# Latent attention on one core: the denominators on 64 partitions, and a transposed output into the out projection

## What was changed

The values lie in pairs of heads with 64 columns of ones between them, so that a value matmul takes 64 columns of values and 64 of ones: 128 rows come out, 64 of weighted values and 64 that all hold the sums. VectorE takes the reciprocal of the 64 rows of sums and multiplies, and writes the result transposed into OT, from which the high and low parts are made directly. The copies to OU, the turns of the sums (`turn_sums`) and the turns before the projection (`turn_out`) are gone. `norm_out`, `split_out`, `high_out`, `add_out` and `project_out` stand at other steps, and the mask of the context maxima is added in place in PSUM.

```diff
-    V = sb("V", [P, 2, NK, H0, E0 + 2])
+    V = sb("V", [P, 2, NK, H0 // 2, 3 * E0])
...
+    rden = sb("rden", [P, CH])
+    OT = sb("OT", [P, 2, KD, S])
+    OS = {x: sb(f"OS_{x}", [P, KD, 2 * P], F32R) for x in ("hi", "lo")}
...
+    def rows_of(h):
+        return (slice(0, E0), slice(E0, P)) if h % 2 == 0 else (slice(E0, P), slice(0, E0))
...
-            pool.memset(V[:, :, :, :, E0:E0 + 1], 1.0).then_inc(s["init"], 1)
+            pool.memset(V[:, :, :, :, E0:2 * E0], 1.0).then_inc(s["init"], 1)
...
             def context_max(v, r):
-                dve.tensor_tensor(mxc[:], cv, k.mask[:, b:b + 1, :].broadcast_to([P, TC, C]), ALU.add)\
-                    .then_inc(s["cm"], 1)
-                dve.wait_ge(s["cm"], 2 * v + r + 1)
-                link(dve.tensor_reduce(m0[:, r * TC:(r + 1) * TC], mxc[:], AX.X, ALU.max, negate=True))
+                link(dve.tensor_tensor(cv, cv, k.mask[:, b:b + 1, :].broadcast_to([P, TC, C]), ALU.add))
+                dve.tensor_reduce(m0[:, r * TC:(r + 1) * TC], cv, AX.X, ALU.max, negate=True).then_inc(s["cm"], 1)
...
             def norm_out(g):
-                dve.wait_ge(s["ot"], g + 1)
-                ov = bank[2 + q][:, 0:TC * 66].rearrange("p (t e) -> p t e", e=66)
-                link(dve.reciprocal(rden[:].unsqueeze(2), ov[:, :, E0:E0 + 1]))
-                dve.tensor_tensor(O[:, b % 2, q * TC:(q + 1) * TC, h * E0:(h + 1) * E0], ov[:, :, 0:E0],
-                                  rden[:].unsqueeze(2).broadcast_to([P, TC, E0]), ALU.mult).then_inc(s["on"], 1)
+                kept, sums = rows_of(h)
+                dve.wait_ge(s["av"], NK * (g + 1))
+                link(dve.reciprocal(rden[kept, :], bank[2 + q][sums, :]))
+                dve.tensor_tensor(OT[kept, b % 2, h // 2, q * CH:(q + 1) * CH], bank[2 + q][kept, :], rden[kept, :],
+                                  ALU.mult).then_inc(s["on"], 1)
...
-                    if st == 4 and u:
+                    if st == 3 and u:
                         norm_out(2 * u - 1)
-                    if st == 13:
+                    if st == 12:
                         norm_out(2 * u)
...
             def keep_v(pr):
-                    act.activation(V[:, b % 2, 1 + 2 * p:3 + 2 * p, :, 0:E0],
-                                   src[:].rearrange("p (t h e) -> p t h e", t=2, e=E0), ACT.Copy).then_inc(s["vk"], 1)
...
+                for t, n in enumerate(tiles_of(pr)):
+                    r, kt = (P, 1 + n % NK) if n % NK != CTX else (C, 0)
+                    for pair in range(H0 // 2):
+                        o = t * D + pair * 2 * E0
+                        i = act.activation(V[0:r, b % 2, kt, pair, :].rearrange("p (g e) -> p g e", e=E0)[:, ::2, :],
+                                           src[0:r, o:o + 2 * E0].rearrange("p (g e) -> p g e", e=E0), ACT.Copy)
...
             def weigh(m):
-                pe.matmul(bank[2 + q][0:E0 + 1, :], V[0:r, b % 2, kt, h, 0:E0 + 1], PR[0:r, m % 4, :],
+                e = h % 2 * E0
+                pe.matmul(bank[2 + q][:], V[0:r, b % 2, kt, h // 2, e:e + P], PR[0:r, m % 4, :],
                           start=kt == 0, stop=kt == NK - 1).then_inc(s["av"], 1)
...
-                if st == 4 and u:
-                    turn_sums(2 * u - 1)
-                if st == 13:
-                    turn_sums(2 * u)
...
-                    if st == 15:
-                        turn_out(r)
-                    if st == 17:
-                        project_out(r)
-            last = 4 * B - 4
-            turn_out(last)
-            turn_sums(2 * NU - 1)
-            project_out(last)
-            turn_out(last + 1)
-            project_out(last + 1)
-            turn_out(last + 2)
+                if r is not None and st == 15:
+                    project_out(r)
+                if v == NU and st in (16, 17):
+                    project_out(last + st - 16)
             project_out(last + 2)
-            turn_out(last + 3)
             project_out(last + 3)
```

More of the change, by code:

```diff
@@ L323, in latent_attention @@
     KB = sb("KB", [P, 2, NKEY], F32R)
-    mxc = sb("mxc", [P, TC, C])
     m0 = sb("m0", [P, TB])
@@ L329, in latent_attention @@
     PR = sb("PR", [P, 4, CH])
[L330 to L335, removed]
+    rden = sb("rden", [P, CH])
+    OT = sb("OT", [P, 2, KD, S])
+    OS = {x: sb(f"OS_{x}", [P, KD, 2 * P], F32R) for x in ("hi", "lo")}
+    names = ("z zt lnf ls pj pv qk vk ssr rn qn tc th tl cc cm cs cd mn rt rk rd sc ex av on oh ol yo xa bo "
              "dve init").split()
@@ L343, in latent_attention @@
     LAG = 3
+    last = 4 * B - 4
     CTX = TB
@@ L378, in out_pair_bank @@
     def out_pair_bank(r):
-        return {4 * B - 4: 6, 4 * B - 3: 7, 4 * B - 1: 3}.get(r, 2)
+        return {4 * B - 4: 6, 4 * B - 3: 7, 4 * B - 2: 0, 4 * B - 1: 1}.get(r, 2)
+    def rows_of(h):
+        return (slice(0, E0), slice(E0, P)) if h % 2 == 0 else (slice(E0, P), slice(0, E0))
     with nc.Block() as block:
@@ L503, in less_max @@
                 n = 2 * v + half
+                dve.wait_ge(s["cm"], 2 * v + half + 1)
                 dve.wait_ge(s["cd"], TB * v + (half + 1) * TC)
@@ L512, in norm_out @@
                 b, h = divmod(u, H0)
-                dve.wait_ge(s["ot"], g + 1)
-                ov = bank[2 + q][:, 0:TC * 66].rearrange("p (t e) -> p t e", e=66)
-                link(dve.reciprocal(rden[:].unsqueeze(2), ov[:, :, E0:E0 + 1]))
-                dve.tensor_tensor(O[:, b % 2, q * TC:(q + 1) * TC, h * E0:(h + 1) * E0], ov[:, :, 0:E0],
-                                  rden[:].unsqueeze(2).broadcast_to([P, TC, E0]), ALU.mult).then_inc(s["on"], 1)
+                kept, sums = rows_of(h)
[3 more added lines that the diff above has]
+                                  ALU.mult).then_inc(s["on"], 1)
             def split_out(r):
                 dve.wait_ge(s["oh"], r + 1)
-                dve.tensor_tensor(OS["lo"][:].rearrange("p t k q -> p (t k q)"), bank[out_pair_bank(r)][:],
-                                  f32(OS["hi"][:]).rearrange("p t k q -> p (t k q)"), ALU.subtract).then_inc(s["ol"], 1)
+                b, i = divmod(r, 4)
+                dve.tensor_tensor(OS["lo"][:], OT[:, b % 2, :, i * 2 * P:(i + 1) * 2 * P], f32(OS["hi"][:]), ALU.subtract)\
+                    .then_inc(s["ol"], 1)
             def add_out(r):
@@ L589, in _ @@
                     r = out_pair_at(u)
[L590 to L594, removed]
-            last = 4 * B - 4
-            split_out(last)
-            add_out(last - 1)
+                    if r is not None:
+                        if st == 10:
+                            split_out(r)
+                        if st == 17:
+                            add_out(r)
+                    if v == NU and st in (15, 16):
+                        split_out(last + st - 15)
             norm_out(2 * NU - 1)
+            split_out(last + 2)
             add_out(last)
-            split_out(last + 1)
             add_out(last + 1)
-            split_out(last + 2)
+            split_out(last + 3)
             add_out(last + 2)
-            split_out(last + 3)
             add_out(last + 3)
@@ L640, in keep_v @@
                 src = bank[turn_bank(pr)]
-                if len(tiles_of(pr)) == 2:
-                    act.activation(V[:, b % 2, 1 + 2 * p:3 + 2 * p, :, 0:E0],
-                                   src[:].rearrange("p (t h e) -> p t h e", t=2, e=E0), ACT.Copy).then_inc(s["vk"], 1)
-                else:
-                    act.activation(V[0:C, b % 2, 0, :, 0:E0], src[0:C, 0:D].rearrange("p (h e) -> p h e", e=E0),
-                                   ACT.Copy).then_inc(s["vk"], 1)
+                for t, n in enumerate(tiles_of(pr)):
[4 more added lines that the diff above has]
+                                           src[0:r, o:o + 2 * E0].rearrange("p (g e) -> p g e", e=E0), ACT.Copy)
+                i.then_inc(s["vk"], 1)
             def high_turned(v, c):
@@ L679, in weights @@
                 act.activation(PR[0:r, m % 4, :], bank[4 + m % 2][0:r, :], ACT.Exp, **bias).then_inc(s["ex"], 1)
[L681 to L685, removed]
             def high_out(r):
-                act.wait_ge(s["o2"], r + 1)
+                b, i = divmod(r, 4)
+                act.wait_ge(s["on"], NQ * H0 * (b + 1) - (1 if i < 2 else 0))
                 if r >= 1:
                     act.wait_ge(s["yo"], r)
-                act.activation(OS["hi"][:].rearrange("p t k q -> p (t k q)"), bank[out_pair_bank(r)][:], ACT.Copy)\
-                    .then_inc(s["oh"], 1)
+                act.activation(OS["hi"][:], OT[:, b % 2, :, i * 2 * P:(i + 1) * 2 * P], ACT.Copy).then_inc(s["oh"], 1)
             norm_ln(0)
@@ L711, in _ @@
                         keep_row(u, 1)
[L712 to L715, removed]
                     if st in TURNS and v < NU:
@@ L730, in _ @@
                     r = out_pair_at(u)
-                    if r is not None and st == 15:
+                    if r is not None and st == 9:
                         high_out(r)
```

(29 more changed lines are left out.)

## What the kernel has to compute

```python
xn = layernorm(x, ln_x_g, ln_x_b)          # context rows
ln = layernorm(latents, ln_l_g, ln_l_b)
q = ln @ Wq.T
kv = jnp.concatenate([xn @ Wkv.T, ln @ Wlkv.T], axis=1)
...
attn = jnp.einsum('bhid,bhjd->bhij', rmsnorm(q) * SCALE, rmsnorm(k))
attn = softmax(where(full_mask, attn, -max))
out = jnp.einsum('bhij,bhjd->bhid', attn, v)
return out.transpose(0, 2, 1, 3).reshape(b, m, INNER) @ Wo.T + bo
```

## Where the time went without the edit

| | before |
|---|---|
| median of 3 runs | 2816.24 us (2811.97 to 2821.54) |
| the profiled execution's own time | 2816.15 us |
| its span | 2814.4 us |
| PE busy in the whole span | 2529.4 us (90%) |
| DVE busy in the whole span | 1530.8 us (54%) |
| ACT busy in the whole span | 1300.8 us (46%) |
| PE, DVE, ACT busy in the stretch 500 to 600 us | 95.59, 55.36, 50.10 us |
| PE, DVE, ACT busy in the stretch 200 to 300 us | 97.69, 52.81, 55.12 us |

### Its profile

The page is one execution under the profiler, slowest core; times in us unless marked ns, Lnnn a source line. Parts: engine busy times, 40 slices in busy tenths (PEclk is TensorE's granted clock), DMA queues, the critical chain, the costliest instruction groups (busy, mean ns, idle before and its releaser), DMA issues.

```text
span 2814.4 us, 32847 instructions
## 1 busy us (share of the span) xinstructions
PE 2529.4 (90%) x11996; PEld 1879.8 (67%) x12004; DVE 1530.8 (54%) x2934; ACT 1300.8 (46%) x2168; POOL 262.2 (9%) x192
## 2 busy tenths in 40 slices
PE   3699999999656558888899999999999999999999
PEld 2355555555333345655688888888888888888887
DVE  5555645545499666664665555444444444444444
ACT  2355555555256223343566444444444444444443
POOL 4110110100100414341000000000000000000000
PEclk9699999999869778999899999999999999999999
DMA  2000000000100000000200000000000000000000
GB/s 87 0 1 1 1 1 1 1 1 1 31 0 0 17 3 1 2 2 2 68 12 9 12 16 12 12 12 12 12 12 16 12 12 12 12 12 4 8 23 31
DMA packets 48285, 33.89 MB, mean 12 GB/s; under 512 B 22736, under 2 KB 43652, under 8 KB 48004
## 3 DMA queue, kind: packets, MB, share of 16 engines
q1 hardware_dynamic: 48132, 31.87, 4.1%
HBM read 27.26 MB, written 4.19 MB: 11 GB/s over the span
## 4 chain that ended last, share of the span: by engine, by line
PE 52%; DVE 0%; DMA 0%; ACT 0%; SPq 0%; issue 0%; DVEq 0%; ACTq 0%
PE psum L2114 25%; PE psum L2127 17%; PE psum L2129 9%; PE psum L2091 0%; PE psum L1019 0%; DMA rawe<-in_L_ffn_W_dram 0%; PE psum L2099 0%; DVE X L1962 0%; DVE X L1968 0%; DVE ZE L1009 0%; DVE zT_lo L1899 0%; SPq L1843 0%; ACT zT_hi L2026 0%; ACT GT L2032 0%; ACT WS L2021 0%
## 5 line engine op out<-in xcount | busy, mean ns | idle before, releaser
L2127 PE MATMUL psum<-WS,hS_hi 128*128 128x512 f32 x2048 | 747.9, 398 | 0.0
L1938 DVE TENSOR_TENSOR hS_lo<-hF,hS_hi 128x512 fp32r<-128x512 f32 x512 | 348.1, 689 | 658.6 <-ACT hS_hi L2056 657.7
L2053 ACT ACTIVATE hF<-psum,b 128x512 f32<-128x512 f32 x512 | 352.9, 689 | 724.5 <-PE psum L2114 724.4
L2114 PE MATMUL psum<-zT_hi,WS 128*128 128x512 f32 x2048 | 644.0, 396 | 2.5 <-DVE zT_lo L1899 2.5
L2129 PE MATMUL psum<-WS,hS_lo 128*128 128x256 f32 x2048 | 572.9, 280 | 0.0
L2127 PEld LDWEIGHTS psum<-WS,hS_hi 128*128 128x128 f32 x2048 | 384.2, 188 | 99.4 <-DVE X L1968 10.1
L2129 PEld LDWEIGHTS psum<-WS,hS_lo 128*128 128x128 f32 x2048 | 386.1, 189 | 21.9
L2114 PEld LDWEIGHTS psum<-zT_hi,WS 128*128 128x128 f32 x2048 | 349.5, 188 | 70.1 <-issue 2.9
L2056 ACT ACTIVATE hS_hi<-psum,b 128x512 fp32r<-128x512 f32 x512 | 349.2, 682 | 0.0
L2114 PE MATMUL psum<-zT_lo,WS 128*128 128x512 f32 x1024 | 319.9, 393 | 0.0
L887 PE MATMUL psum<-PR,V 128*65 128x512 f32 (+1 forms) x576 | 295.9, 595 | 0.0
(11 more groups left out here) (322 smaller groups left out, 2983.8 us busy)
## 6 DMA issues: line engine op xcount, KB each, us to landing
rawe<-in_L_ffn_W_dram SPq DMA_DIRECT2D x64, 256.0 KB, 2.8
X<-in_x_dram SPq DMA_DIRECT2D x4, 1024.0 KB, 11.3
out_dram<-X SPq DMA_DIRECT2D x8, 512.0 KB, 2.9
QB<-RW SPq DMA_DIRECT2D x128, 0.5 KB, 1.7
b<-in_L_ffn_b_dram SPq DMA_DIRECT2D x1, 1024.0 KB, 6.8
H<-in_L_ffn_w_down_dram SPq DMA_DIRECT2D x1, 704.0 KB, 6.9
H<-in_L_ffn_w_gate_dram SPq DMA_DIRECT2D x1, 640.0 KB, 4.5
H<-in_L_ffn_w_up_dram SPq DMA_DIRECT2D x1, 640.0 KB, 5.8
```

The source lines that it names most:

```text
L1938: dve.tensor_tensor(hS["lo"][:, m % NH, :], hF[:, m % 2, :], f32(hS["hi"][:, m % NH, :]), ALU.subtract).then_inc(s["hs"], 1)
L2053: act.activation(hF[:, m % 2, :], bank[4 + m % 2][:], ACT.Gelu_apprx_tanh, bias=bias)
L2114: i = pe.matmul(bank[4 + m % 2][:], w1(x, e % 2, kk, f), zT[y][:, kk, c * CH:(c + 1) * CH], start=j == 0, stop=j == 5)
L2127: pe.matmul(bank[t].rearrange("p (x d) -> p x d", x=2), hS["hi"][:, m % NH, t * P:(t + 1) * P], w2_both(e % 2, f), start=f == 0, stop=False)
```

## Timing with the edit

New time over old: 1.0295, so slower.

The changed kernel takes 2898.71 us, median of 4 runs (2894.93 to 2903.62), against 2815.03 us before (2811.97 to 2821.54): a ratio of 1.0295, 95% interval 1.0269 to 1.0322. It is slower, as forecast, but by 84 us where 44 were predicted, and the time lies above the predicted range.

The account below looks back on a forecast made before the run. The prediction took TensorE to bound the attention stage, busy 95.6 of 100 us. Its terms: 2816 - 30 (turns removed) + 72 (waits behind the reciprocal) + 3 (stage end) = 2861 us; predicted 2860, between 2824 and 2892 us.

Parts of the forecast that it names:

- the lower clock behind the waits: Attention stage: the forecast had no term for TensorE running at a lower clock after waiting; its size was nothing.
- TensorE bounds the stage: Mid attention stage: TensorE busy 95.6 of 100 us, VectorE 55, so turns taken off TensorE shorten the stage.
- the wider weight load hides behind the matmul before it: Value matmul: keeps 512 columns and two passes, its wider weight load hidden behind the previous pass; no cost added.
- The reciprocal's price: norm_out on VectorE: 5.75 ns per element, so 3.1 us for 512 elements; with the product 3.9 us instead of 0.6.
- The rival, that the price falls off at length: The 512-element reciprocal takes only 0.7 us, TensorE hardly waits, 2787 us; chance of faster by over 0.3%: 0.10.
- The waits behind the reciprocal: Twice per unit TensorE waits behind norm_out, at step 3 and step 12: together 72 us.
- the head turn that needs `low_turned`: Step 3: norm_out and low_turned(2) run late, so the fifth head turn waits 2 us, in 14 units.
- the coarse pass that needs the maxima of the one before: Step 12: norm_out stands between coarse_max(3) and coarse_max(4), so coarse(5) waits 2.9 us, in 15 units.
- The turns taken off: TensorE: 32 turns of the sums and 64 for the out projection removed, with their waits, saving 30 us.
- The 6 us of waits for OU: Turns of the sums: some 6 us of TensorE waits for OU saved, beside 12.7 us busy for 31 turns.
- The waits for the split: Turns before the out projection: about 5 us of waits for their split saved, beside 64 turns of 0.15 us.
- The end of the stage: Stage end: two pairs move into the loop but the large norm_out is exposed, 3 us more.

## Afterwards

### Why the prediction was right in its direction and short in its size

The prediction said 2860 us, between 2824 and 2892; measured are 2898.71 us. The main cause of the loss is the reciprocal of 64 x 512 elements on VectorE, 3353 ns where one of 128 x 4 took 179 ns, twice in each of 16 units: with it cut to 16 columns (most of the divisions left out) and all else of the change kept, the kernel takes 2791.8 us, 107 us less, and faster than before. While it runs, VectorE cannot finish what TensorE needs next; TensorE waits, and after many of these waits it works for a while at half its clock. The step of the prediction that failed is the clock: it priced TensorE's own work at full speed and put nothing for the lower clock behind the waits, which cost 38 us.

Point by point:

- **TensorE bounds the stage, and the wider weight load hides behind the matmul before it: right.** With the value matmul alone widened to 128 rows the kernel took 2816.2 us, a ratio of 1.0006 (0.9989 to 1.0023).
- **The reciprocal's price, estimated from 4 and 16 elements at 5.75 ns per element, or 3.1 us: right, a little low.** Measured are (3353 - 179) / 508 = 6.2 ns per element. The rival, that the price falls off at length, is out: the product of the same size takes 688 ns, the reciprocal almost five times as much. The Trainium skill (VectorE: DVE Perf Modes, "First, the fixed hardware budget") says that `Reciprocal` is an iterative divide with a repeat count of 8. The trace shows no repeat count; with 3353 ns against 688 for the product it fits an operation that works on each element several times.
- **The waits behind the reciprocal: right in their sum, and on average.** The forecast was 2 us in 14 units for the head turn that needs `low_turned` (VectorE's step before it), and 2.9 us in 15 units for the coarse pass that needs the maxima of the one before, 72 us in all. TensorE waited 27.6 us longer for `low_turned`, in 14 waits of 1.9 to 2.0 us, and 45.4 us longer for the maxima, together 73.0 us. The second kind was no wait of 2.9 us in each unit: 15 long waits came to 47 us, six of them of 1.9 to 2.1 us and nine of 3.5 to 4.8 us.
- **The lower clock behind the waits, put at nothing: the step that failed.** After the waits the granted clock fell to 0.50, the level of 1.2 GHz, mostly for 3 to 4 us, and was so 0.91 to 0.93 in half of the windows of 20 us, where before it was 1.00 in all but two. By windows, the stage lost 41.1 us of full-speed time where it had lost 3.4: 38 us. In the kernel with the short reciprocal it lost none, so this belongs to the waits. The Trainium skill (TensorE: Matmul & The Clock Gate, "Part 1: The HAM clock gate") says that the throttled clock is the default state and that activity releases it, and its table has two levels, 1.2 and 2.4 GHz. The windows of this trace agree: 0.50 where TensorE restarts after the wait, and 1.00 again behind that.
- **The turns taken off, 30 us: too high.** With the reciprocal short the kernel gained 20.7 us (2812.5 to 2791.8). The terms named for it, 12.7 us, 6 us, 64 turns of 0.15 us and 5 us, add up to 33 us and not to 30. Of them the busy time was real: in the stage TensorE was busy 657.5 us before and 637.3 us with the short reciprocal, 20.2 us less. The 11 us of waits were not: TensorE's idle time in the stage stayed as it was, 98.6 and 99.0 us. The 6 us of waits for OU stood before the weight loads (their row in the kernel before stands below the list), and not before the matmuls, which in the loop never stood idle for OU. The waits for the split did go from the loop, but the wait for the maxima rose from 18.2 to 23.6 us, since TensorE reaches `coarse` sooner and VectorE is no faster.
- **The end of the stage, 3 us more: about right.** From the last value matmul of the stage to its end it took 14.9 us before and 13.6 us after, and two projections of about 1.7 us each had moved ahead of it: some 2 us more. The longer reciprocal by itself puts 3.1 us there.

```profile
L893 PEld LDWEIGHTS psum<-ident,OU 65*128 65x128 f32 x124 | 12.6, 141 | 18.1 <-issue 12.1 <-ACT OU L685 5.8
```

With the 38 us of the clock the forecast of 2861 us would have been 2899, the measured time, but that is luck in part. Against the kernel with the short reciprocal, the changed one waits 40.0 us longer for the maxima, 27.6 for `low_turned`, 3.1 for the last reciprocal at the end, and 5.9 us less for the split of the normalised rows, which the forecast did not name: 65 us, where it had 72 + 3. The turns were priced 9 us too high and the waits 10 us, and the two cancel.

The pieces fit. Between the kernel with the short reciprocal and the changed one the stage grows by 843.3 - 736.3 = 107.0 us; these waits and the clock's 41.1 us make 105.9. TensorE's idle and busy times in the stage part it the same way: idle 99 to 165 us, busy 637 to 679 us. With only the reciprocals of the second halves long, those ahead of `low_turned`, the kernel took 2842.4 us; with only those of the first halves, ahead of the maxima, 2853.5 us.

Where the reciprocal stands and how long it is in one piece matter, but they are not all. With it cut in four pieces, spread over steps, the kernel took 2850.8 us: 48 of the 107 us were gone, and with them the longest waits. The other 59 us stayed, about 39 as more and shorter waits and 18 through the clock, while VectorE's work rose by 1 us per half. What share of those is VectorE's total alone, and what the later end of the last piece, stays open. A reciprocal of this length added alone to the old kernel, at the old places, took it from 2815.5 to 2895.3 us, so a loss of this size needs nothing else of the change.

### What to carry to other kernels

Replicating a denominator over 64 partitions by the matmul costs TensorE nothing here, but it turns a reciprocal of 4 elements per partition into one of 512, and an element of the reciprocal cost 6.2 ns where one of the product cost 1.3 (688 ns for 512): price it from two rows of different length. When an engine off the critical path gets a block of several microseconds, look for what the bounding engine needs from behind it, step by step, even where the busy share (55 rising to 66 of 100 us) leaves room. And when a forecast makes TensorE wait 2 us or more, add what it loses on restarting at 1.2 GHz: here 1.7 us for each fall of the clock shown, behind a wait of 1.9 us as behind one of 4.7 us, and 38 us for 73 us of added waits.

### What the runs showed of the hardware that was not expected

- A wait of TensorE of 1.9 us was enough for the granted clock to fall to 0.50 mostly for 3 to 4 us behind it, in some places and not in others: with only the reciprocals ahead of `low_turned` long, ten of 14 waits of 1.9 to 2.0 us were followed by a fall, 1.7 us of full-speed time each. A long wait is no sure sign either: with only the reciprocals ahead of the maxima long, no fall followed a wait of 3.6 us that ended at 285 us.
- From 130 to 740 us before, TensorE's waits were of at most 1.5 us, and the clock was 1.00 but for one fall, between 385 and 395 us, ahead of which no long wait stands. With the short reciprocal, waits of up to 1.6 us in the loop were followed by none.
- A reciprocal takes 3343 ns on 64 x 512 elements from SBUF and 3353 ns from PSUM; 954 ns on 64 x 128, 253 ns on 64 x 16: 6.3 ns for each further element from 16 to 128, and 6.2 from 128 to 512.
